# Attention's output added onto a copy of the input by accumulating DMA, in a fused attention and mixture-of-experts layer

## The edit

The input is copied to the output array at the start, and each quarter of a batch's normalised attention output is added onto it by an accumulating DMA that GpSimd issues; the array "norm" is gone. Routing loads one array, the output, and has no residual addition and no store of it. The routing's offsets, the first tick of the sums (641 in place of 637) and the ticks at which the sums are loaded change.

```diff
+            for b in range(NB):
+                sp.dma_start(out_dram[b].rearrange("(p t) c -> p (t c)", p=P), x[b].rearrange("(p t) c -> p (t c)", p=P)
+                             ).then_inc(x_copied, DMA)
-            def store(b):
-                for n in range(NX):
-                    hold(sp, norm_ready, b * TB + (n + 1) * NC, sp_held)
-                    sp.dma_start(norm_v[bass.ds(b * NX + n, 1)].rearrange("n p t c -> (n p) t c"),
-                                 att[:, n * NC:(n + 1) * NC, :]).then_inc(norm_out, DMA)
...
+            def add_norm(b):
+                for n in range(NX):
+                    pool.wait_ge(norm_ready, b * TB + (n + 1) * NC)
+                    pool.dma_start(x1_v[b * NX + n], att[:, n * NC:(n + 1) * NC, :], accum_op=ALU.add
+                                   ).then_inc(norm_out, DMA)
+            for b in range(NB):
+                if b == 1:
+                    pool.wait_ge(x_copied, NB * DMA)
+                if b:
+                    add_norm(b - 1)
+                with pool.Fori(0, HEADS // 2) as j:
...
+            add_norm(NB - 1)
...
-    R0, R_EVERY = 20, 35
+    R0, R_EVERY = 22, 35
-    RESIDUAL, STATS, ROOT, NORM, TRANS, PARTS_AT, LOGITS, PICKS_AT, EXPS, PLACES = 0, 5, 8, 9, 16, 24, 26, 27, 32, 36
+    STATS, ROOT, NORM, TRANS, PARTS_AT, LOGITS, PICKS_AT, EXPS, PLACES = 0, 4, 5, 14, 22, 24, 25, 30, 34
-    C0 = e_at[-1] + 28
-    C_EVERY = 15
+    C0 = e_at[-1] + 32
+    C_EVERY, LEAD = 15, 16
...
-            def load_x(g):
+            def load_x1(g):
                 if g > 1:
-                    sp.wait_ge(x1_out, (g - 1) * DMA)
                     sp.wait_ge(h2_ready, (g - 1) * GT)
-                sp.dma_start(x1[:], x_v[g]).then_inc(x_in, DMA)
-
-            def load_norm(g):
-                sp.wait_ge(hT_psum, g * GT)
-                if g > 1:
-                    sp.wait_ge(h2_out, (g - 1) * DMA)
-                sp.dma_start(h2[:], norm_v[g]).then_inc(x_in, DMA)
+                sp.dma_start(x1[:], out_v[g]).then_inc(x_in, DMA)
...
+            load_x1(1)
             sp.dma_start(wr_raw[:], Wr.rearrange("(k p) e -> p k e", p=P)).then_inc(load, DMA)
...
-                if k == C0 - 10:
-
-                    sp.wait_ge(y_psum, NE)
-                    sp.wait_ge(added, NE * DMA)
-                    load_acc(0)
-                    load_acc(1)
-                    load_acc(2)
-                for c in range(AS, NG):
-                    if k == max(C0 + C_EVERY * (c - 1) + 1, SPAN * (c + 1) if c < LAST else 0):
+                for c in range(NG):
+                    if k == max(C0 - LEAD + (6 * c if c < AS else C_EVERY * c), SPAN * (c + 1) if EARLY_SUMS <= c < LAST else 0):
+                        if c == 0:
+                            sp.wait_ge(y_psum, NE)
+                            sp.wait_ge(added, NE * DMA)
                         load_acc(c)
...
-            def residual(g):
-                dve.wait_ge(x_in, g * 2 * DMA)
-                dve.tensor_tensor(x1[:], x1[:], h2[:], ALU.add).then_inc(x1_ready, 1)
...
             def ln(g):
+                dve.wait_ge(hT_psum, g * GT)
+                if g > 1:
+                    dve.wait_ge(h2_out, (g - 1) * DMA)
                 ln_rstd(g - 1)
```

More of the change, by code:

```diff
@@ L99, in score_groups, with attention_block @@
             for g in range(0, len(banks), 2)]
-def attention_block(nc, x, wq, wk, wv, tau, nu, Sg, Su, norm_dram, out_dram, h2_dram, acc_dram, keep):
+def attention_block(nc, x, wq, wk, wv, tau, nu, Sg, Su, out_dram, h2_dram, acc_dram, keep):
     NB, T, C = x.shape
@@ L135, in attention_block @@
     x_v = x.rearrange("b (t p) c -> b p t c", p=P)
-    norm_v = norm_dram.rearrange("(n t p) c -> n p t c", p=P, t=NC)
+    x1_v = out_dram.rearrange("b (n t p) c -> (b n) p t c", p=P, t=NC)
     with ExitStack() as ctx:
@@ L228, in attention_block @@
         x_in = sem("x_in")
-        norm_out = sem("norm_out")
+        norm_out, x_copied, h2_stored = sem("norm_out"), sem("x_copied"), sem("h2_stored")
         consts = sem("consts")
@@ L285, in _ @@
             with sp.Fori(1, NB - 1) as b:
-                store(b - 1)
                 load_x(b + 1)
-            store(NB - 2)
             sp.wait_ge(hT_psum, NB * TB)
@@ L296, in _ @@
                     sp.wait_ge(norm_out, (NB - 1) * NX * DMA)
[L297 to L304, removed]
+                    sp.dma_start(x1, out_dram[0][0:GT * P].rearrange("(t p) c -> p t c", p=P)).then_inc(x_in, DMA)
+            sp.wait_ge(h_ready, NB * TB + GT)
+            sp.dma_start(h2_dram.rearrange("(g t p) c -> g p t c", p=P, t=GT)[0], h2[:]).then_inc(h2_stored, DMA)
+            sp.wait_ge(h2_stored, DMA)
+            sp.wait_ge(norm_out, NB * NX * DMA)
         @block.gpsimd
@@ L322, in _ @@
             pool.tensor_copy(id16[:], ident[:]).then_inc(consts, 1)
[L325 to L334, removed]
+            def add_norm(b):
[9 more added lines that the diff above has]
+                with pool.Fori(0, HEADS // 2) as j:
+                    for g in MASKED:
+                        for s in range(2):
+                            i = 2 * g + s
+                            hold(pool, exp_ready, j * PG + (2 + b * PAIRS * PG + i + 1), pool_held)
+                            for at, kb, qb, n in groups[g]:
+                                if kb == qb:
+                                    block_at = probs[:, i % GROUPS, at:at + P]
+                                    last = pool.tensor_tensor(block_at, block_at, tri[:], ALU.mult)
+                            last.then_inc(p_ready, 1)
+            add_norm(NB - 1)
         @block.tensor
@@ L628, in stats @@
                 def stats(self):
-                    dve.wait_ge(x_in, (NB + 2) * DMA)
-                    dve.tensor_tensor(x1, x1, h2[:], ALU.add).then_inc(h_ready, 1)
-                    dve.wait_ge(h_ready, NB * TB + 1)
+                    dve.wait_ge(x_in, (NB + 1) * DMA)
                     ln_var(self.steps, ln_stats(x1, range(GT)), 0, GT)
@@ L831, in early_parts, with ffn_block @@
     return [(views[:, n, 0], views[:, n, 1]) for n in range(EARLY)]
-def ffn_block(nc, x, norm_dram, Wr, rbias, Wg, Wu, Wd, Sg, Su, Sd, h2_dram, hT_dram, sh_dram, tok_dram, acc_dram,
+def ffn_block(nc, x, Wr, rbias, Wg, Wu, Wd, Sg, Su, Sd, h2_dram, hT_dram, sh_dram, tok_dram, acc_dram,
               out_dram, keep):
@@ L848, in ffn_block @@
     assert 2 * NE == P and F == P and CAP == P and HC == 8 and KC == 4
-    x_v = x.rearrange("b (n t p) c -> (b n) p t c", p=P, t=GT)
-    norm_v = norm_dram.rearrange("(g t p) c -> g p t c", p=P, t=GT)
     out_v = out_dram.rearrange("b (n t p) c -> (b n) p t c", p=P, t=GT)
@@ L976, in ffn_block @@
         wr_hi_done, wr_done = sem("wr_hi_done"), sem("wr_done")
-        x_in, x1_ready, x1_out = sem("x_in_sh"), sem("x1_ready"), sem("x1_out")
+        x_in = sem("x_in_sh")
         h2_ready, h2_out = sem("h2_ready"), sem("h2_out")
@@ L1072, in _ @@
                          ).then_inc(emptied, DMA)
-            load_x(1)
-            load_norm(1)
             for k in range(END):
@@ L1079, in _ @@
                     sp.dma_start(raw_of(2), PARTS[2][0]).then_inc(raw_in[0], DMA)
-                for r in group_at(k, RESIDUAL + 2):
-                    sp.wait_ge(x1_ready, r)
-                    sp.dma_start(out_v[r], x1[:]).then_inc(x1_out, DMA)
                 for r in group_at(k, TRANS - 1):
@@ L1086, in _ @@
                     if r < LAST:
-                        load_x(r + 1)
+                        load_x1(r + 1)
                 for r in group_at(k, PARTS_AT):
@@ L1090, in _ @@
                     sp.dma_start(hT_dram[r], hT_r[:].rearrange("p h k c -> p (h k c)").bitcast(F32)).then_inc(hT_out, DMA)
-                    if r < LAST:
-                        load_norm(r + 1)
                 if g < LAST and u >= HC and j == TICKS - 1:
@@ L1097, in _ @@
                 if k == r_at[LAST] + PLACES + 12:
-                    sp.wait_ge(x1_out, LAST * DMA)
                     sp.wait_ge(hT_out, LAST * DMA)
@@ L1201, in _ @@
                 for c in sums_at(k, 10):
-                    if c == 0:
-                        pool.wait_ge(x1_out, LAST * DMA)
                     accumulate(c)
@@ L1629, in _ @@
                     lo_weights(WEIGHTS_AT.index(k))
-                for r in group_at(k, RESIDUAL):
-                    residual(r)
                 for r in group_at(k, STATS):
-                    dve.wait_ge(x1_ready, r)
+                    dve.wait_ge(x_in, r * DMA)
                     ln_stats(r - 1, [x1[:, t, :] for t in range(GT)])
                 for r in group_at(k, NORM):
-                    dve.wait_ge(x1_ready, r)
                     ln(r)
@@ L1669, in layer @@
     NE = Wg.shape[0]
-    norm_dram = nc.dram_tensor("norm", (N, C), F32, kind="Internal").ap()
     h2_dram = nc.dram_tensor("h2", (N, C), F32, kind="Internal").ap()
@@ L1682, in layer @@
         }
```

(4 more changed lines are left out.)

## The computation

```python
x = x + layernorm(attention(layernorm(x)))        # causal, q k v of unit length, no output projection
x = x + layernorm(ffn(layernorm(x)))

# ffn, on N = 4096 rows "flat"
scores = softmax(flat @ Wr + router_bias)
topk_scores, topk_idx = top_k(scores, 4)          # normalised to sum 1
xb = rows of flat, placed by expert, at most CAP = 128 of each
h  = silu(xb @ Wg[e]) * (xb @ Wu[e])
yb = h @ Wd[e]
out = sum over a token's experts of yb * weight   # scatter-add
out = out + sum over s of (silu(flat @ Sg[s]) * (flat @ Su[s])) @ Sd[s]
```

## Where the time went without the edit

| | before |
|---|---|
| time, median of 3 runs | 1808.83 us (1807.37 to 1814.03) |
| profiled execution: time | 1820.83 us |
| profiled execution: span | 1819.1 us |
| TensorE busy | 1639.4 us (90%) |
| VectorE busy | 921.0 us (51%) |
| ScalarE busy | 825.3 us (45%) |
| GpSimd busy | 552.7 us (30%) |
| moved by DMA | 206.96 MB |
| mean granted clock of TensorE | 0.953 |

### Profiler output for the unedited kernel

One profiled execution on the slowest core, in us unless ns is written; L12 is line 12 of the kernel. 1 busy time (PEld: TensorE's weight loads), 2 busy tenths in 40 slices (PEclk: granted clock), 3 DMA queues, 4 the chain that ended last, 5 costly groups with the idle time before them and its releaser, 6 DMA issues. The chain is left out here.

```text
span 1819.1 us, 26554 instructions
## 1 busy us (share of the span) xinstructions
PE 1639.4 (90%) x8992; PEld 1116.0 (61%) x8992; DVE 921.0 (51%) x2064; ACT 825.3 (45%) x1006; POOL 552.7 (30%) x813
## 2 busy tenths in 40 slices
PE   5979999799997999979958898899999999999786
PEld 4753357533575335743326776778888888888665
DVE  5865339753397534964546567562212212212355
ACT  2557745577456774558734233332222222222243
POOL 0004420044200442015524334544334434433100
PEclk9989999899998999989978999899999999999898
DMA  6010000200002000022124566544788887885694
GB/s 231 1 47 1 0 1 1 93 1 0 2 1 93 1 0 1 12 82 70 46 88 149 185 234 212 203 176 151 213 248 204 226 238 198 225 241 112 180 266 116
DMA packets 97308, 206.96 MB, mean 114 GB/s; under 512 B 13247, under 2 KB 13375, under 8 KB 95408
## 3 DMA queue, kind: packets, MB, share of 16 engines
q1 hardware_dynamic: 74032, 152.29, 24.2%
q0 software_dynamic: 23168, 53.22, 13.7%
HBM read 130.25 MB, written 77.79 MB: 114 GB/s over the span
## 5 line engine op out<-in xcount | busy, mean ns | idle before, releaser
L333 POOL TENSOR_TENSOR probs<-probs,tri 128x128 f32<-128x128 f32 x512 | 229.0, 471 | 693.7 <-ACT probs L510 691.9
L510 ACT ACTIVATE probs<-ps_att,tau_sb 128x1024 f32<-128x1024 f32 (+1 forms) x320 | 338.6, 1116 | 116.1 <-PE ps_att L420 115.6
L445 PE MATMUL ps_att<-probs,v_now 128*33 128x512 f32 (+3 forms) x1536 | 283.2, 497 | 0.5
L750 DVE COPY sums<-ps_att 33x512 f32<-33x512 f32 x128 | 88.0, 687 | 233.7 <-PE ps_att L445 231.7
L420 PE MATMUL ps_att<-qT,kT 128*128 (+4 forms) x768 | 165.3, 335 | 31.1 <-ACT probs L510 26.2
L69 PE MATMUL ps_ffn<-hT_now,weights 128*128 128x512 f32 x384 | 174.2, 454 | 14.8 <-DVE prod_sh L1511 11.2
L1141 POOL DMA_INDIRECT tok<-pair,cell x128 | 132.1, 1032 | 167.0 <-DVE cell L1568 130.4
L445 PEld LDWEIGHTS ps_att<-probs,v_now 128*33 128x33 f32 x1536 | 77.1, 111 | 155.1 <-issue 126.2
L69 PE MATMUL ps_att<-weights,hT_hi 128*128 128x512 f32 x384 | 164.4, 428 | 7.9 <-issue 5.7
L1185 POOL DMA_INDIRECT acc<-y,tok_tab x64 | 100.9, 1576 | 211.4 <-DMA acc<-y,tok_tab 134.0
L420 PEld LDWEIGHTS ps_att<-qT,kT 128*128 (+1 forms) x768 | 62.1, 98 | 163.0 <-issue 103.8
(11 more groups left out here) (184 smaller groups left out, 2796.8 us busy)
## 6 DMA issues: line engine op xcount, KB each, us to landing
w_gu<-in_L_ffn_Wg SPq DMA_DIRECT2D x64, 256.0 KB, 3.1
w_gu<-in_L_ffn_Wu SPq DMA_DIRECT2D x64, 256.0 KB, 3.6
w_d<-in_L_ffn_Wd SPq DMA_DIRECT2D x64, 256.0 KB, 4.5
hT<-hT_route SPq DMA_DIRECT2D x7, 2048.0 KB, 7.7
hT_now<-hT POOLq DMA_DIRECT2D x7, 2048.0 KB, 11.1
xb<-in_L_attn_x SPq DMA_DIRECT2D x4, 2048.0 KB, 8.5
norm<-att SPq DMA_DIRECT2D x16, 512.0 KB, 2.8
h_sh<-norm SPq DMA_DIRECT2D x8, 1024.0 KB, 10.6
```

What stands on the lines that cost most here:

```text
L333: last = pool.tensor_tensor(block_at, block_at, tri[:], ALU.mult)
L445: last = pe.matmul(ps[s * ODD:s * ODD + VW, BANK_SUM + f, col:col + n * P], v_now[:, slot, s, kb, :], probs[:, (2 * g + s) % GROUPS, at:at ...
L510: act.activation(probs[:, i % GROUPS, 0:width], ps[:, (i % 2) * GB:(i % 2 + 1) * GB, :].rearrange("p a b -> p (a b)")[:, 0:width], ACT.Exp ...
L750: dve.tensor_copy(sums[rows, f * BANK:(f + 1) * BANK], ps[rows, BANK_SUM + f, :]).then_inc(sums_done, 1)
```

## On the chip

New time over old: 0.9898, so faster.

| | before | after |
|---|---|---|
| time, median of 13 runs each | 1807.48 us (1801.07 to 1821.71) | 1787.06 us (1784.21 to 1802.87) |
| ratio, 95% interval | | 0.9898 (0.9872 to 0.9924) |
| profiled execution: span | 1819.1 us | 1783.7 us |
| TensorE busy | 1639.4 us | 1621.7 us |
| VectorE busy | 921.0 us | 901.7 us |

The kernel became faster by 1.0%, which is 18.4 us of 1807.5, with an interval of 13.7 to 23.1 us. The two profiled spans are 35.4 us apart: the profiled execution of before is one of its slower ones (1820.8 us against a median of 1807.5), that of after lies near its median (1785.7 against 1787.1).

A forecast was written before the change was run, and what follows sets the result against it. The prediction took TensorE to set the pace in routing, held up by VectorE's layer norm. Its terms were 1808.8 - 15 - 4 - 5 + 4 + 3 = 1791.8, say 1791 us, range 1772 to 1806.

The forecast's parts named there:

- Routing: Routing stage, 960 to 1240 us: about 15 of TensorE's 19.3 us of waits for the layer norm come back.
- the clock's part: Routing stage: some 4 us more, because the clock row reads 8 in two slices and 9 in all full ones.
- The norm's two ticks: Routing: the norm moves two ticks forward against the same transposes; part of the 15 us, no size of its own.
- The last stage: Last stage: VectorE waits 16.8 us for the first sums, TensorE 10.9 us behind it; 5 us net expected back.
- the combination now stands behind the eighth product, so the products TensorE needs go first: Last stage: VectorE's order at the first sums no longer holds up TensorE's products; the reason given for 5 us net.
- The end of attention: Last attention stores: accumulating half-megabyte ones estimated at 6 to 7 us, against 2.8 plain, end attention 4 us later.
- The router's weights behind 1 MB: Start of the stage after attention: the 1 MB load ahead of the routing weights costs about 3 us more.
- The way to the other side: Late accumulations: VectorE waits some 8 us before each of three batches' first pairs, ending near 1825 us; slower given 0.09.
- The copies of the input: Copy of the input to the output: runs in a stretch with idle DMA queues and costs nothing.

## Looking back

### Why the prediction was right in its time and wrong about one cause

The forecast was 1791 us, in a range of 1772 to 1806; measured were 1787.06 us, 1.0% faster than before. The gain has two causes of like size, both shown by taking them apart: with the last stage's schedule put back, the rest of the change alone gave 0.9941 of the time before, and that schedule alone on the kernel before gave 0.9952. The schedule's part comes from the last four sums, which follow each other faster: from the first of them to the end it is 83.2 us before and 73.7 after. The other part is routing, shorter by 22 us, less 8.5 us that the end of attention and the router's weights cost.

**Routing: right in kind, the clock's part too small.** The forecast said that TensorE's 19.3 us of waits for the layer norm in routing would mostly go, 15 us, and give 4 us of clock besides, because the load of the array norm, which came late in three of the seven groups, and the residual addition leave VectorE's way and the norm moves two ticks forward against TensorE's transposes. The wait fell to 5.6 us, and routing went from a mean of 311.9 us (two traces with the old routing) to 289.7 (four with the new one): 22 us where 19 were forecast. TensorE's idle time has 13.0 us of it (31.6 to 18.6 in the mean of the same traces), and its busy time for the same matmuls, some 1325, 9.2 us (280.3 to 271.1), with a mean granted clock of 0.93 and 0.95 in the old and of 0.95 to 0.99 in the new routing. So the term of the clock was sized at less than half of what it measured, and that of the waits about right.

Two of the reasons were tested. A VectorE pass of the addition's size put back made routing 11.3 us longer, a load of 1 MB put back at the place of the late one 7.5 us longer, so neither carries it alone. VectorE made the pass, and waited for the load, four ticks later than in the kernel before, and of the 13.7 us by which the wait for the norm fell the pass brought back 4.7 and the load 1.0. The norm's two ticks, and the store of the sum that routing no longer makes, were put back in no run. In the kernel before, 35 ticks took 36.7 us, so two ticks are some 2 us for each of the six waits, an estimate, and that may be a good part of it. So where the larger part of that wait's fall comes from stays open.

**The last stage: gain forecast, wrong mechanism, and too small.** The forecast said that the combination of the first sums, moved behind the eighth product, would spare TensorE a part of its 10.9 us of waiting, 5 us net. The schedule alone measured 8.7 us, and the runs place it elsewhere: with the first three sums put back to their old ticks the kernel stayed at 0.9918, not told apart from the change's 0.9898, while the last four sums put back alone took it to 0.9967. Between each of these four and the next, ScalarE computes two SiLUs of the shared MLP. Both stood behind the sum's normalisation in its order; now the first stands ahead of it. VectorE's wait for these SiLUs fell from 14.1 to 1.5 us, the sums follow each other every 13.0 to 13.5 us in place of 15.0 to 16.4, and the stretch from the first of them to the end went from 83.2 us, in each of three traces, to about 74, in each of five. The step that failed is "the combination now stands behind the eighth product, so the products TensorE needs go first": it took the longest single wait for the price. That wait depends on when the experts' scatter-adds land; the last of them starts 17 to 23 us after TensorE's last expert transposes in these traces. Where it starts late, TensorE idled 10.9 and 11.6 us ahead of the last four sums with the old place of the first three, and still 7.1 us with the new one, and the stretch was no shorter (69.4 and 70.7 us against 71.2); where it starts early, the old place cost 1.6 us. That the last stage gained as forecast is luck as far as the reason goes.

Each switch of ScalarE's function in that chain is a table load of 1.28 us in the trace. The Trainium skill (page "ScalarE: Activation LUTs", section "What ACT_TABLE_LOAD costs") gives about 1283 ns for the load and 1380 ns of draining on top, for every switch to a different set. The trace agrees with the load, but this chain doesn't show the draining: the SiLU begins 10 ns after its table load ends, and that load 20 ns after the activation ahead of it. Reordering within ScalarE's queue, at 8.7 us, gained more here than one saved load of 1.28 us would have.

**The end of attention: right in kind, mis-sized.** The forecast was that the last, now accumulating, stores would delay the next stage by 4 us, at 6 to 7 us each. One takes 6.1 us in the median, but the last four queue up: in the trace after they land 5.7, 7.9, 9.6 and 11.2 us after their issue, VectorE's norm ends at 940.3 us and TensorE restarts at 952.8, where before it was 942.2 and 946.6. Over all traces TensorE's restart came 5.5 us later (947.9 in the mean of two, 953.3 of six). By the Trainium skill (page "DMA: Bandwidth & Descriptors", section "Anatomy of one DMA — SWDGE (gpsimd) path") a software-queue DMA takes about 2.0 us plus its bytes at 436 GB/s, which would be 3.2 us for half a megabyte, an estimate. The shortest of these accumulating ones took 5.6 us, so the measurement decides.

**The router's weights behind 1 MB: right.** The router's weights and bias are now loaded behind 1 MB for the next group's routing, for which 3 us were forecast; from TensorE's restart to the first logits it went from 10.1 us (mean of two) to 12.9 (mean of six). The chain of waits of the kernel after shows the bias landing 7.63 us after its issue:

```profile
953.74 7.63 DMA bias_sb<-in_L_ffn_router_bias
961.37 0.02 issue
961.39 0.41 ACT wr L1407
```

**The way to the other side** was that accumulations landing late would hold VectorE ahead of three batches' first pairs of heads, by 8 us each. They did hold it, by 11.1 us in three waits of at most 3.9 us (1.8 in all before, with plain stores), but at a place where TensorE doesn't wait for VectorE: TensorE's largest wait in attention, for ScalarE's exponentials, is 26.2 us before and 25.7 after, none of its longer waits there grew by more than 0.1 us, and attention's norm ended 1.9 us earlier, not later. The copies of the input, one for each batch, landed after 24.3 us in the median and delayed nothing that the traces show.

The sum of what the traces and runs show is -22 - 9 + 5.5 + 3 = -22.5 us, against a gain of 18.4 us by the ratio (13.7 to 23.1); the 4 us between are within what executions differ by and weren't placed. The forecast's own terms came to -17 us. They were 7 us short on the two gains and 1.5 us on the cost at the end of attention; that the total still came within 1.5 us of the measured gain is partly luck.

### What to carry to other kernels

Where every engine runs a fixed order, price a shift of a few ticks by which instructions change places in each engine's queue, and look for the one that repeats: here a wait of 5 us that came three times outweighed the one long wait that the trace puts first. A wait that hangs on a DMA chain with its own jitter may be worth less, on average, than one trace shows. A term for the clock is best read as the busy time of the same matmuls, from event to event: here it was 9 us of 22. And when an addition moves into a DMA, count what its longer landing delays at the next barrier: here it gave back 5.5 us of the 22 that routing gained.

### What the runs showed of the hardware that was not expected

The experts' scatter-adds, a chain in which each waits for the one before, fell behind TensorE by amounts that differ between the traces although that stage is the same in all eight: the last of them starts 16.6 to 18.3 us after the experts' last transposes in five and 22.1 to 22.9 us in three. The stretch to the last four sums follows it (58 to 62 or 69 to 71 us), also between two kernels that have the same order up to there (61.0 us in the change, 71.2 with only the last four sums put back). What makes the scatter-adds fall behind is open; no run was made for it. In these traces the three late ones are those with the old ticks of the last four sums, which come later than the scatter-adds.

Accumulating stores of half a megabyte took 5.6 us at the least and 6.1 in the median, against a median of 2.8 for plain stores of the same size, and each occupied GpSimd's queue for about 1.2 us.
